# Second attention: unused products ahead of the first block, and each group's logarithm, inversion and output in three different blocks

**Trace summary.** How to read it: one execution, slowest core, us unless ns; L and a number is a source line. 1 busy time by engine, 2 the same in 40 slices (tenths; PEclk the granted TensorE clock), 3 DMA queues, 4 the chain that set the end, 5 groups by cost and what they waited for, 6 DMA issues and landing times. The chain is left out here.

```text
span 1671.0 us, 38567 instructions
## 1 busy us (share of the span) xinstructions
PE 1525.5 (91%) x13838; PEld 820.4 (49%) x13838; DVE 1285.2 (77%) x1898; ACT 1298.8 (78%) x2494; POOL 507.2 (30%) x736
## 2 busy tenths in 40 slices
PE   8999999999996999999999999999999996684397
PEld 5555555555552343434434343435777752233386
DVE  5777777777758799999999999984764536887375
ACT  5777777777771799999999999998778858986287
POOL 1222222222236000110010101212889941224476
PEclk9999999999995699999999999999999988897699
DMA  2121123232201201101100111103334410003221
GB/s 85 22 94 56 56 75 130 75 130 75 88 17 41 104 17 27 22 4 28 25 14 12 26 24 32 32 4 60 78 72 102 83 36 0 1 0 146 63 64 34
DMA packets 54413, 85.81 MB, mean 51 GB/s; under 512 B 23744, under 2 KB 29512, under 8 KB 53904
## 3 DMA queue, kind: packets, MB, share of 16 engines
q1 hardware_dynamic: 48912, 77.24, 17.3%
q0 software_dynamic: 5376, 6.96, 1.5%
HBM read 33.24 MB, written 24.44 MB: 35 GB/s over the span
## 5 line engine op out<-in xcount | busy, mean ns | idle before, releaser
L1029 DVE TENSOR_REDUCE m_half_max<-m_pairs 128x2 f32<-128x1024 f32 x512 | 588.6, 1215 | 27.3 <-PE m_pairs L858 27.0
L950 ACT ACTIVATE m_probs<-m_ring 128x512 f32<-128x512 f32 x1024 | 543.2, 597 | 72.3 <-PE m_ring L868 54.6
L316 ACT ACTIVATE a_probs<-a_scores,a_neg_max 128x1024 f32<-128x1024 f32 x256 | 285.4, 1115 | 122.2 <-DVE a_neg_max L328 122.2
L328 DVE TENSOR_REDUCE a_neg_max<-a_scores 128x1 f32<-128x1024 f32 x257 | 310.5, 1215 | 90.1 <-PE a_scores L242 90.1
L884 PE MATMUL m_acc<-m_probs,m_v_aug 128*32 128x256 f32 (+1 forms) x4032 | 332.3, 403 | 0.0
L868 PE MATMUL m_ring<-m_q,m_k 32*128 32x512 f32 x1024 | 323.8, 505 | 6.0 <-DMA m_q<-sorted_results 4.1
L858 PE MATMUL m_pairs<-m_k,m_q 16*128 16x512 f32 x1024 | 267.9, 520 | 14.5 <-DVE m_half_max L1029 10.2
L868 PEld LDWEIGHTS m_ring<-m_q,m_k 32*128 32x128 f32 x1024 | 150.9, 185 | 235.2 <-ACT m_probs L950 146.5
L242 PE MATMUL a_scores<-a_q,a_k_own 64*128 64x512 f32 x516 | 258.4, 617 | 6.0 <-ACT a_probs L316 5.6
L242 PE MATMUL a_scores<-a_q,a_k_other 64*128 64x512 f32 x516 | 256.8, 617 | 1.3 <-ACT a_probs L316 0.8
L374 POOL TENSOR_TENSOR a_scaled<-values,a_inv 128x128 f32<-128x128 f32 x256 | 102.7, 401 | 371.3 <-DVE a_inv L355 240.5
(11 more groups left out here) (309 smaller groups left out, 2037.1 us busy)
## 6 DMA issues: line engine op xcount, KB each, us to landing
sorted_tokens<-a_blank SPq DMA_DIRECT2D x8, 2176.0 KB, 7.3
e_gates<-sorted_results SPq DMA_DIRECT2D x64, 256.0 KB, 9.1
a_k_other<-a_k_own SPq DMA_DIRECT2D x66, 128.0 KB, 2.3
m_k<-m_k_init SPq DMA_DIRECT2D x8, 512.0 KB, 3.8
m_q<-xT SPq DMA_DIRECT2D x8, 512.0 KB, 4.3
f_records<-sorted_tokens SPq DMA_DIRECT2D x40, 68.0 KB, 1.8
e_w<-e_w_dram SPq DMA_DIRECT2D x1, 2064.0 KB, 8.7
xT<-x_t_dram SPq DMA_DIRECT2D x4, 512.0 KB, 6.6
```

Of the source, the lines that this page charges most:

```text
L316: nc.scalar.activation(probs[:, g, :], scores[:, slot(h * G + g), :], ACT.Exp, bias=neg_max[:, g:g + 1], accum_out=total[:, g:g + 1]).then ...
L328: nc.vector.tensor_reduce(neg_max[:, i % G:i % G + 1], scores[:, slot(i), :], AX, ALU.max, negate=True).then_inc(max_done, 1)
L950: nc.scalar.activation(probs[:, u % SLOTS, head, :], ring[:, bank, :], ACT.Exp, scale=0.5).then_inc(ring_taken, 1)
L1029: nc.vector.tensor_reduce(half_max[:, pair // PAIRS % 2, at:at + 2], pairs[:, pair % 2, :, :], AX, ALU.max).then_inc(pair_taken, 1)
```

**Timings so far.**

| what | value |
|---|---|
| median of 3 runs | 1690.28 us (1672.95 to 1694.64) |
| profiled execution, its time | 1672.91 us |
| its span in the profile | 1671.0 us |
| mean granted TensorE clock | 0.946 of full |
| PE, DVE, ACT, POOL busy | 91%, 77%, 78%, 30% |
| granted clock, 510 to 565 us of the span | 0.50 |
| granted clock, 570 to 1160 us of the span | 1.00 |
| L1029 DVE reductions for maxima, 512 of them | 588.6 us busy, 27.3 us idle before them |
| of that idle time, waits for L858 from 572 to 1150 us | 14.2 us in 27 waits |
| L950 ACT exponentials, 1024 of them | 543.2 us busy |

**Task.**

```python
Q, K, V = x @ q_w + q_b, x @ k_w + k_b, x @ v_w + v_b        # 16 heads, 4 channels each are used
attn = softmax(einsum('bhsk,bhtk->bhst', Q[..., :4], K) / 2)
ao   = einsum('bhst,bhtv->bhsv', attn, V)
mla_out = concat([ao, 0]) @ o_w + o_b
probs = softmax(mla_out @ router_w + router_b)               # then the two best of 8 experts
```

**Modification.** Before the first block, each of the 24 leading pairs is followed by a product of a 128x128 weight with 256 columns into a bank of the ring that scores use later; nobody reads the result. The order list moves X from the first block of a group (its block 0) to block 1, unit 4, L to block 0, unit 6, and O from block 0, unit 7, to block 2, unit 4. GpSimd's `normalize`, the product of sums and inverse, moves to block 1; the router product waits for O in its new place.

```diff
+FINISH_AT = {(0, 6): "L", (1, 4): "X"}
...
-    last = first and number > 0
+    part = n % GROUPS if number >= GROUPS else None
...
-                if last and (u, at % HG) in ((4, 2), (4, 0)):
-                    items.append(("XL"[at % HG // 2], None, None))
+                if at % HG == 2 and (part, u) in FINISH_AT:
+                    items.append((FINISH_AT[part, u], None, None))
...
-        if last and u == 1:
+        if part == 0 and u == 1:
             items.append(("S", None, None))
...
-        if n % GROUPS == 3 and number > GROUPS and u == 2:
+        if part == 2 and u == 4:
+            items.append(("O", None, None))
+        if part == 3 and u == 2:
             items.append(("R", None, None))
...
-        if last and u == 7:
-            items.append(("O", None, None))
...
+    HALF = BANK // 2
...
-                    pe.wait_ge(ring_taken, by_scalar(UNIT_AT[GROUPS * (f + 1), "O"]))
+                    pe.wait_ge(ring_taken, by_scalar(UNIT_AT[GROUPS * (f + 1) + 2, "O"]))
...
+                def fill_array(pair):
+
+                    at = PAD + S + pair % 4 * HALF
+                    nc.tensor.matmul(ring[:, pair % 3, 0:HALF], w_group[:, 0:D], xT[:, at:at + HALF], start=True, stop=True)
+
                 for pair in range(PAIRS + LEAD):
                     largest(pair)
+                    fill_array(pair)
...
-                    if n % GROUPS == 0 and number:
+                    if n % GROUPS == 1 and number >= GROUPS:
                         normalize(number // GROUPS - 1)
```

**Predicted.** VectorE's reductions bound the second attention from 570 us; before, half-clock TensorE and SyncE's queue. Products +1 us, spreading 6 us gained: 5 us less, 1685 us against the median, 1668 against the profiled run; 1680 us taken, range 1661 to 1698.

**After the run.** New time over old: 1.0058, so slower.

| what | before | after |
|---|---|---|
| median of 20 runs each | 1672.12 us (1668.99 to 1694.64) | 1683.58 us (1676.11 to 1702.57) |
| span of the profiled execution | 1671.0 us | 1680.1 us |
| ratio after to before | | 1.0058, 95% interval 1.0037 to 1.0079 |
| store of block 0's maxima | 528.13 us | 541.63 us |
| store of block 31's maxima | 1124.37 us | 1131.08 us |

The kernel became slower by 0.58% by this ratio; the medians lie 11.5 us apart, the profiled spans 9.1 us. The three runs of before that were known at first had a median of 1690.28 us; twenty give 1672.12.

What follows compares the result with a forecast made beforehand.

Steps and rivals of the forecast that it cites:

- The spreading: ScalarE's logarithm, inversion, copy and output, crowded in one block in four, are spread; seven groups, 6 us counted as gain.
- The step that failed: Lead before block 0: clock rises early, some three pairs come 0.7 us late each, about +2 us for first maxima.
- The way to slower: Clock stays low in the lead: pairs every 1.83 us, maxima 11 us late, lead 17 us late, end near 1700 us.
- What decides block 1: Block 1 waits for maxima stored after buffer set-up at 557 us; TensorE idles some 8 us, so +1 us counted.
- The price of a product: TensorE in the lead: an unused product costs half a 512-column product, 0.51 us at full clock, 1.04 at half.
- The base: Whole-kernel start: 5 us less gives 1685 us against the median, 1668 against the profiled run; 1680 us taken.

Runs made afterwards that it cites:

- spreading alone: Changed kernel without the unused products, only logarithm, inversion and output spread, against the kernel before: 1667.23 us against 1670.82 us, ratio 0.9961.
- narrow products: Changed kernel with 24 unused products of 64 columns instead of 256, against the kernel before: 1671.75 us against 1670.82 us, ratio 0.9985.
- four more products ahead of the lead: Changed kernel plus four unused 256-column products at the end of the stage before, against the kernel before: 1679.31 us against 1671.56 us, ratio 1.0039.
- wide products: Changed kernel with unused products of 512 columns instead of 256: span 1694.0 us, 13.9 us above the kernel after, one execution.

**Why the prediction had the wrong sign.**

**Main cause.** The unused products made the kernel slower, because the clock stayed at half all through the lead. Behind each of 24 leading pairs they put 1.15 us of TensorE's time, of which VectorE's pace hides only 0.4: pairs came every 1.87 us instead of 1.13. The store of the first maxima came 13.5 us late, SyncE's buffer set-up followed it, and block 1 began 13.2 us late (574.70 instead of 561.54 us). The spreading gave back 6.5 us on the way to the last store, at which the kernel was 6.7 us late, and took 1.2 us at the tail of the stage; the profiled execution ended 9.1 us later. With the products alone the kernel was 1.11% slower (interval 0.52% to 1.70%); with the spreading alone 0.39% faster (0.06% to 0.71%).

**The step that failed** is the one that said the clock would rise early in the lead, after some three pairs, at +2 us for the first maxima. It carried over to the lead what the trace of the kernel before showed behind the first projection, a whole-array product of 512 columns at 565 us: a rise some 3 us later. That rise was no accident of one trace: in all seven traces in which the clock was at half when this projection came, it was at full 1.9 to 3.6 us after the projection's start. But in none of eight traces did it rise in the lead. Twenty-four whole-array products of half the projection's columns left the granted clock at 0.50 with PE busy 10.00 of 10 us, and so did 24 of the projection's own shape in a lead of 65 us. And it rose near 543.5 us, in block 0, in a kernel with no product in the lead. So such a product between pairs is not enough; what else it took is open. The Trainium skill, "TensorE: Matmul & The Clock Gate", section "What's actually happening", says that "the default state is throttled, and activity releases the throttle". Here about 45 us of gapless activity, with whole-array products in it, did not release it, so the measurement decides: that rule alone is no ground for counting on full clock.

**The way to slower, undersized.** The forecast had priced a low clock in the lead at 11 us for the first maxima, 16 pairs of 0.7 us; measured were 13.5. The combined row maxima came 12.1 us late (537.65 instead of 525.55 us), and VectorE handles two more late pairs before it turns them into rows. The 17 us by which the lead would end late did not count, as block 1 waits for its maxima.

**What decides block 1: right.** The forecast said that block 1 waits for its maxima behind SyncE's buffer set-up, so that a faster block 0 gains nothing. With the spreading alone TensorE finished block 0 5.8 us earlier, as the clock happened to rise in it, and block 1 still began at 561.27 us. It began at half clock after 7.70 us of waiting, as forecast too. With products behind the last 8 pairs only, block 0 began 3.8 us late and block 1 on time, at 561.40 us; the kernel was as fast as with the spreading alone, within 1 us.

**The price of a product: near.** It was put at 0.51 us at full clock and 1.04 at half; on TensorE's way it took 0.63 and 1.15. In one trace that caught both clocks, pair and product took 1.05 us at full and 1.87 at half. So at full clock VectorE's 1.13 us a pair should have hidden them; no trace has a whole lead at full clock to show it.

**The spreading: right in size.** 6 us were counted for seven groups. Alone it moved the last store 6.6 us earlier and the span from 1671.0 to 1664.6 us; over all runs the gain lies between 1 and 12 us. Not every wait of VectorE went: 8.9 us in 18 waits were left where there had been 12.8 in 24.

**The base: wrong.** The forecast started from 1690.28 us, a median of three runs, and read their scatter as late rises of the clock that the products might cure. Twenty runs have a median of 1672.12 us. The products cured no scatter: with them the runs lie between 1676 and 1703 us. Of 29 more runs of the kernel before, the four of 1683 to 1690 us had a mean clock of 0.937 to 0.939, those under 1673 us 0.944 to 0.952, so the scatter goes with the clock; where in the kernel they lost it no trace shows. That the forecast of 1680 us lies within 4 us of the measured 1683.58 is luck: the base was 18 us too high, and 10 us were taken off for a change that added 11.5.

**What to carry to other kernels.**

Work added to warm an engine has to be priced at the cold rate, where it is paid, and against the engine that sets the pace there: 1.05 us for a pair and its product would fit under VectorE's 1.13, but 1.87 us put the first maxima 13.5 us late. Ask what waits for the stretch that is being stretched, and follow it through every engine on the way: behind the last eight pairs the same products were free, since block 1 was held by the buffer set-up and not by the end of the lead. That the clock rises behind an instruction in one place does not say that it will in another; before counting on it, look in the trace for a stretch where the same kind of work is going on and the clock does not move.

**What the runs showed of the hardware.**

- The clock fell around a stage change in which TensorE idled 2.25 to 4.4 us. With 2.25 us it was still full for another 2 us of work, then fell while TensorE was busy.
- Once it had fallen it stayed at half to the end of the lead in all eight traces, and rose behind the lead at quite different points:

| kernel | first instruction at full clock | first projection began | full clock, after its start |
|---|---|---|---|
| before | 568.56 us | 565.03 us | 3.5 us |
| after | 560.41 us | 578.19 us | 2.7 us |
| products alone | 583.18 us | 579.57 us | 3.6 us |
| spreading alone | 543.68 us | 564.75 us | 2.7 us |
| products behind the last 8 pairs | 547.50 us | 564.88 us | 3.5 us |
| narrow products | 569.71 us | 566.98 us | 2.7 us |
| four more products ahead of the lead | 580.51 us | 578.61 us | 1.9 us |
| wide products | 581.50 us | 593.21 us | was at full |

- So the time at half was 38 us in one trace and over 70 us in three. In the kernel with the products alone PE was busy 28.8 of the 29 us from 550 to 579 us, in blocks 0 and 1, at 0.50. The rise behind the projection comes in every trace that could show it; why there and not in the lead is open.
- The clock also fell in the middle of the stage while PE was busy: for some 20 us in the kernel with the products alone (790 to 820 us, 7 us lost), and for less time in all others but the one with products behind the last 8 pairs (granted clock 0.66 from 930 to 935 us before).
- At half clock a 128x128 product of 64 columns took 0.62 us of TensorE's time, more than half of the 1.15 us of one with 256 columns.
